# Rows of places and rows of signs for a token list: which engine makes which rows

## The diff under test

Four of a group's eight columns (1, 3, 5 and 7, `GP`) have their row of places `oh_lo` made by POOL, with its own semaphore. The columns that take signs from ACT go from five (0, 2, 3, 5, 6) to four (0, 2, 4, 6), so the columns with an `oh_hi` from DVE go from three to four. PE waits for the engines that made a column's operands. The products, their order and the rings stay as they are.

```diff
-        UP = (0, 2, 3, 5, 6)
+        UP = (0, 2, 4, 6)
+
+        GP = (1, 3, 5, 7)
...
+            def positions(f):
+                pool.wait_ge(lo_ready, f + 1)
+                pool.wait_ge(consts16, 4)
+                if f:
+                    for i in range(YR):
+                        pool.wait_ge(yb_loaded[i], 16 * (SLOTS // YR))
+                for i in range(SLOTS):
+                    n = f * SLOTS + i
+                    if i % TOPK in GP:
+                        if n >= OH:
+                            pool.wait_ge(hot_used, n - OH + 1)
+                        nc.gpsimd.tensor_scalar(oh_lo[i % OH], iota_lo[:, :], lo_f[:, i:i + 1],
+                                                tok_id[:, i // TOPK:i // TOPK + 1], ALU.is_equal, ALU.mult
+                                                ).then_inc(gp_ready, 1)
...
             for f in range(2):
+                positions(f)
                 experts(f)
                 combine(f)
...
-                    nc.vector.tensor_scalar(oh_lo[i % OH], iota_lo[:, :], lo_f[:, i:i + 1], tok_id[:, t:t + 1],
-                                            ALU.is_equal, ALU.mult).then_inc(hot_ready, 1)
+                    if i % TOPK not in GP:
+                        nc.vector.tensor_scalar(oh_lo[i % OH], iota_lo[:, :], lo_f[:, i:i + 1], tok_id[:, t:t + 1],
+                                                ALU.is_equal, ALU.mult).then_inc(hot_ready, 1)
...
-                    pe.wait_ge(hot_ready, n + 1 + own)
+                    by_gp = n // TOPK * len(GP) + sum(k <= n % TOPK for k in GP)
+                    pe.wait_ge(hot_ready, n + 1 - by_gp + own)
+                    if i % TOPK in GP:
+                        pe.wait_ge(gp_ready, by_gp)
```

More of the change, by code:

```diff
@@ L248, in macaron_kernel @@
         up_ready = sem("up_ready")
+        gp_ready = sem("gp_ready")
         idx_step = sem("idx_step")
```

## The computation

```python
x = x + 0.5 * _L0_ffn_ref(_layernorm(x, axis=-1), ...)
x = x + _L0_attn_ref(_layernorm(x, axis=-1), ...)
x = x + 0.5 * _L0_ffn_ref(_layernorm(x, axis=-1), ...)
...
probs = jax.nn.softmax(logits.astype(jnp.float32), axis=-1)
top_vals, top_idx = lax.top_k(probs, TOP_K)          # TOP_K = 8, E = 64
top_vals = top_vals / jnp.sum(top_vals, axis=-1, keepdims=True)
comb = jnp.zeros((T, E), h.dtype).at[jnp.arange(T)[:, None], top_idx].add(top_vals)

def body(acc, xs):
    wgu, wd, w_e = xs
    g, u = jnp.split(jnp.dot(h, wgu.T), 2, axis=-1)
    eo = jnp.dot(jax.nn.silu(g) * u, wd.T)
    return (acc + eo * w_e[:, None], None)
```

## The kernel as it stood

| | before |
|---|---|
| device time, median of 3 runs | 2131.22 us (2130.02 to 2132.66) |
| device time of the profiled execution | 2128.6 us |
| span of the profiled execution | 2125.9 us |
| granted TensorE clock, mean, as a share of full speed | 0.816 |
| PE / PEld busy | 1407.3 us (66%) / 1058.5 us (50%) |
| DVE busy | 1064.4 us (50%) |
| ACT busy | 657.5 us (31%) |
| POOL busy | 1124.7 us (53%) |

### One profiled run, no edit

How to read it: one execution, slowest core, us unless ns; L and a number is a source line. 1 busy time by engine, 2 the same in 40 slices (tenths; PEclk the granted TensorE clock), 3 DMA queues, 4 the chain that set the end, 5 groups by cost and what they waited for, 6 DMA issues and landing times.

```text
span 2125.9 us, 30803 instructions
## 1 busy us (share of the span) xinstructions
PE 1407.3 (66%) x8000; PEld 1058.5 (50%) x8001; DVE 1064.4 (50%) x3298; ACT 657.5 (31%) x1345; POOL 1124.7 (53%) x1203
## 2 busy tenths in 40 slices
PE   3786799999998424557688548799999996000000
PEld 3662388888886302234345423688888874000000
DVE  5569733443432345567765689334334432333333
ACT  2327633333332101223333249233333332000000
POOL 1000277767665377777700000666776763777776
PEclk7668899999998756778889769899999998555555
DMA  9100066666669433333300530466666686334333
GB/s 319 62 21 1 26 185 193 195 195 196 196 194 127 121 106 101 103 111 107 109 21 11 188 70 1 141 195 191 196 193 193 195 162 126 114 115 125 115 114 113
DMA packets 152783, 278.97 MB, mean 131 GB/s; under 512 B 21958, under 2 KB 112265, under 8 KB 151436
## 3 DMA queue, kind: packets, MB, share of 16 engines
q0 software_dynamic: 55296, 151.07, 28.0%
q1 hardware_dynamic: 97420, 127.17, 18.6%
HBM read 181.68 MB, written 96.47 MB: 131 GB/s over the span
## 4 chain that ended last, share of the span: by engine, by line
PE 49%; DVE 15%; POOL 15%; DMA 10%; issue 8%; ACT 2%; POOLq 0%; DVEq 0%; ACTq 0%; SPq 0%
PE bank L1300 14%; PE bank L1319 14%; POOL wd L465 14%; PE bank L1281 6%; DVE work L883 5%; DMA xn_dram<-work 3%; DMA work<-xn_dram,idx 3%; PE bank L1310 3%; PE bank L1199 2%; DMA wd<-y_dram,pos_u 2%; PE bank L1376 2%; DVE work L886 2%; PE bank L1416 2%; DVE x L953 1%; POOL work L452 1%
## 5 line engine op out<-in xcount | busy, mean ns | idle before, releaser
L452 POOL DMA_INDIRECT work<-xn_dram,idx x640 | 605.0, 945 | 670.9 <-DVE idx L901 392.8
L465 POOL DMA_INDIRECT wd<-y_dram,pos_u x512 | 502.8, 982 | 211.2 <-issue 137.1
L953 DVE SCALAR_TENSOR_TENSOR x<-wd,w,x 128x256 f32<-128x256 f32 x512 | 237.4, 482 | 266.5 <-DMA wd<-y_dram,pos_u 266.5
L1300 PE MATMUL bank<-wgu,work 128*128 x2560 | 340.2, 288 | 3.9 <-DVE work L906 3.9
L1319 PE MATMUL bank<-wd,work 64*128 x1280 | 324.3, 394 | 21.1 <-ACT work L555 3.6
L1300 PEld LDWEIGHTS bank<-wgu,work 128*128 128x128 f32 x2560 | 309.1, 197 | 58.5 <-issue 58.5
L1319 PEld LDWEIGHTS bank<-wd,work 64*128 64x128 f32 x1280 | 230.1, 189 | 87.3 <-issue 58.3
L921 DVE COPY work<-bank 128x512 f32<-128x512 f32 x160 | 110.7, 692 | 238.2 <-PE bank L1319 238.2
L913 DVE SCALAR_TENSOR_TENSOR work<-work,bank 128x256 f32<-128x256 f32 x160 | 67.4, 422 | 304.2 <-PE bank L1310 210.5
L1281 PE MATMUL bank<-ident,work 128*128 128x128 f32 x1280 | 169.2, 276 | 39.0 <-DMA work<-xn_dram,idx 39.0
L550 ACT ACTIVATE work<-bank 128x256 f32<-128x256 f32 x160 | 61.5, 384 | 369.8 <-PE bank L1300 369.8
(11 more groups left out here) (162 smaller groups left out, 1397.3 us busy)
## 6 DMA issues: line engine op xcount, KB each, us to landing
y_dram<-work SPq DMA_DIRECT2D x160, 512.0 KB, 3.4
wgu<-in_gate_up SPq DMA_DIRECT2D x8, 2048.0 KB, 19.1
work<-xn_dram,idx POOLq DMA_INDIRECT x640, 3.6
wd<-in_down SPq DMA_DIRECT2D x4, 2048.0 KB, 41.1
xn_dram<-work SPq DMA_DIRECT2D x16, 512.0 KB, 3.3
wd<-y_dram,pos_u POOLq DMA_INDIRECT x512, 2.8
result<-x SPq DMA_DIRECT2D x8, 512.0 KB, 3.5
x<-in_x SPq DMA_DIRECT2D x1, 3072.0 KB, 13.1
```

The source lines that it names most:

```text
L452: nc.gpsimd.indirect_dma_start(out=xg[t % RING], out_offset=None, in_=xn_dram, in_offset=bass.IndirectOffsetOnAxis(ap=idx[:, t:t + 1], axis=0)
L465: nc.gpsimd.indirect_dma_start(out=yb[i % YR], out_offset=None, in_=y_dram, in_offset=bass.IndirectOffsetOnAxis(ap=pos_u[:, at_col:at_col ...
L953: nc.vector.scalar_tensor_tensor(out=x[:, t, :], in0=yb[i % YR], scalar=w8[:, w:w + 1], in1=x[:, t, :], op0=ALU.mult, op1=ALU.add).then_in ...
L1300: i = nc.tensor.matmul(gu_ps[par][:, t * P:(t + 1) * P], eT[par][:, k, t * P:(t + 1) * P], wgu[:, bass.ds(e + k * E * P, P)], start=(k == ...
```

## A guess before measuring

DVE and ACT were taken to fill each 2.42 us group of the lists; DVE and POOL contending would make it 2.63 us, 0.21 us more, 13 us over 64 groups: 2144 us, 8 times in 10 between 2100 and 2172.

## On the chip

The edit cost 2.2% of the run time.

With the change the kernel took 2174.99 us (2174.31 to 2179.62, 4 runs), beside 2130.62 us for the kernel before (2125.77 to 2132.66, 4 runs): 44 us more, ratio 1.0216 with a 95% interval of 1.0194 to 1.0239. The profiled execution took 2174.92 us, its span is 2173.2 us.

What follows compares the result with a forecast made beforehand.

Steps and rivals of the forecast that it cites:

- What bounded the kernel: While the two lists are made, 11 DVE instructions (2.39 us) and 5 of ACT (2.38 us) fill a 2.42 us group.
- the lists lie wholly on the path: Both token lists, 64 groups and 155 us, lie on the path, since gathers wait for the finished list.
- the price of GpSimd's instruction: POOL's row of places in the lists: two operations over 128 columns estimated at 0.40 us, 1.6 us a group.
- the sum "if the engines do not disturb each other": In the lists, ACT would set the pace: 0.52 us less a group, 33 us in all, 2098 us.
- The contest of VectorE and GpSimd: In the lists, DVE and POOL keep each other waiting: 2.63 us a group, 0.21 us more, 13 us in all.
- The other outcome that the prediction weighed: In the lists, waits fit both engines' slack and ACT sets 1.90 us a group: 2098 us; chance of faster 0.38.

Runs made afterwards that it cites:

- the separate measurement: Kernel before, with rows of places timed ahead of its first stage: GpSimd alone 0.796 us a row, median 0.937 us beside a VectorE working without gaps.

## Review

### Why the prediction was right in its direction and wrong in its size and its cause

The change was forecast to cost 13 us, with 2144 us in all; it cost 44 us, and 2175 us lies above the range that was given (2100 to 2172 us).

What bounded the kernel was read rightly. While the two token lists are made, VectorE was busy without a gap, and a group of eight columns took its 11 instructions, whatever their width. The prediction put one each 0.217 us, 2.39 us a group, from a count that ran a little high; their starts are 0.220 us apart, which gives the group's 2.42 us. It had ScalarE's five rows of signs (its operand for five of the eight columns) fill the group as well, at 0.476 us each. That was the pace of the list and not ScalarE's own: unhindered, its rows start 0.453 us apart, so four of them need 1.81 us and not 1.90 us. With one of ScalarE's five rows given to VectorE and nothing on GpSimd, 12 instructions a group, the kernel took 11.3 us more, against 12 us by that count. That the lists lie wholly on the path held too: they grew by 48.3 us in the trace and the span by 47.3 us.

**The step that failed is the price of GpSimd's instruction, the one that makes a row of places (`oh_lo`).** The prediction took 0.40 us for two operations over 128 columns, from a 4-column f32 tensor_scalar of 0.234 us and a select over 128 columns of 0.314 us. It takes 0.796 us alone with VectorE idle, and 0.806 us in the changed kernel, where one starts each 0.794 us. Four of them are 3.17 us a group where the group had taken 2.42 us; 0.75 us times 64 groups is 48 us. This is the main cause of the slowdown. GpSimd was busy 30.00 of 30 us in the lists, while VectorE had 4.8 us and ScalarE 8.5 us of gaps. With one operation instead of two in GpSimd's rows (0.636 us each), and all other instructions kept, a list took 76.2 us instead of 103.8 us, and 44 us above the kernel before became 2 us under it. With GpSimd's four rows kept and the fifth row of signs put back on ScalarE, and so less for VectorE, the ratio to before stayed at 1.022.

Both rows that the estimate was drawn from were of another form. A 4-column instruction of the form that the change uses, f16 with two scalars read from memory, takes 0.39 us and not 0.234 us, and the other 124 columns add as much again. Alone, such rows start 0.776 us apart. With that price the sum "if the engines do not disturb each other" would have been 4 x 0.776 = 3.10 us a group, 44 us more and 2175 us in all, without any contest.

**The contest of VectorE and GpSimd was the reason given for the loss, and it wasn't the reason.** The prediction let the two wait for each other and set the group at 2.63 us for it. They do disturb each other: GpSimd's row rose from 0.796 to 0.937 us beside a VectorE without gaps, and with two rows of eight on GpSimd each one stretched a VectorE row from 0.30 to 0.44 us. In the changed kernel this is nearly hidden. VectorE's rows of places rose from 0.306 to 0.394 us, but it has time to spare; GpSimd's rows start 0.794 us apart beside it and 0.776 us apart alone, which is about 5 of the 48 us, and its last rows of a list, made when VectorE had finished, took 0.785 us each. So the direction was right partly by luck: a real effect, priced at 0.7 us a group in the wrong place, stood in for an instruction that was twice as long as estimated.

The Trainium skill ("SBUF — State Buffer", Who interferes with whom) has GpSimd and a VectorE in a two-port mode hold a shared pair of ports in turn, the second one blocked until the first has finished. The runs agree that VectorE's rows and GpSimd's disturb each other, but by 0.14 us, and not by the 0.79 us of a whole GpSimd instruction: beside GpSimd's rows of 0.937 us, VectorE went on to finish a row each 0.23 us. The Trainium skill ("GPSIMD Engine Reference", Engine selection) sends elementwise work to VectorE, but calls one-input work on GpSimd roughly line-rate. At 128 columns of f16 GpSimd starts a row each 0.776 us and VectorE each 0.22 us, a ratio of 3.5, and the measurement decides.

The other outcome that the prediction weighed, 2098 us with ScalarE setting the pace, was never open. It needed GpSimd's four rows in less than the 1.90 us a group that were put down for ScalarE. With two rows on GpSimd, where its own time (1.6 us a group) did fit, the contest gave the gain of one VectorE instruction a group back: 2125.5 us beside 2126.93 us, ratio 0.9989 (0.9977 to 1.0001).

One thing looks like a cause and isn't. TensorE's granted clock stays at 0.50, the lower level of 1.2 GHz, through both lists of the changed kernel, where it had been 0.90 to 1.00. But in the kernel before, in the first 5 us of the first list, TensorE started 17 columns at a granted clock of 0.50, 0.30 us apart, the pace of the whole list, while the changed kernel asks for one each 0.39 us. The slower clock goes with sparser work on TensorE and does not set the pace.

### What to carry to other kernels

Before work goes to an idle engine, measure that very instruction there, with its width, type, number of operations and scalars from memory: an estimate from neighbouring forms was off by a factor of two here, and an engine that was free became the slowest of four. In a ring of shared buffers, find the bound by the engine that has no gap, not by the name on the last wait: POOL was busy 30.00 of 30 us, and TensorE's waits were put down to DVE. Count the contest as well: with two rows of eight on POOL, each cost DVE about 0.14 us, two thirds of the instruction that it saved. With one row taken over from ACT in return, they gave nothing; two rows moved with nothing taken over were not measured.

### What the runs showed of the hardware that was not expected

- A GpSimd tensor_scalar on f16 with two scalars from memory took 0.39 us for 4 columns and 0.796 us for 128; one operation over 128 columns took 0.620 us, two operations with immediate scalars 0.641 us. The durations and the pace do not tell the same: in this order, the instructions start 0.36, 0.776, 0.58 and 0.72 us apart. By the pace, which is what a stage pays, the second operation with its scalar from memory costs 0.20 us, and scalars from memory instead of immediate ones 0.06 us for the two (0.16 us by the durations).
- Who pays for the contest differs from run to run, though both engines are without a gap in each of these two. In the separate measurement, GpSimd rose by 0.14 us a row and VectorE's instructions from 0.218 to 0.232 us each. With GpSimd's one-operation rows in the lists, GpSimd's rows start 0.58 us apart as they do alone, and VectorE's instructions 0.29 us apart instead of 0.22 us. What decides it was not tried.
